# One inverse root for all blocks, attention stacks filled early, and a new order of ScalarE and VectorE work in the deep layers

## What was changed

In the norms, the statistics of all 32 blocks are taken first, one inverse root serves them all, and the scaled blocks have two buffers. In `prepare` every buffer is double as well, ScalarE writes the first bf16 part (VectorE did), the loops are unrolled, and GpSimd sets v and both stacks there; the queue fills the stacks of quads 0 and 1 during groups 4 to 7. The attention reads v where it lies, without the copy `v_cur`. In the deep layers ScalarE copies the turned k ahead of its squares of q, VectorE's deviation of the MLP stands between the rotation of q and that of k, and the taking over of the next layer's rotary tables stands later in its slot.

```diff
-    def vector(self, dve, t):
+    def scale(self, dve, t):
         n = self.GROUP
+        dve.wait_ge(self.turned, START + max(t - 1, 0))
         for k in range(n):
...
+            b = t * n + k
+            dve.tensor_scalar(self.xn[:, t % 2, k, :], self.x_all[:, b, :], self.mv[:, b, 0:1],
+                              self.root[:, 0, b:b + 1], ALU.subtract, ALU.mult).then_inc(self.normed, 1)
...
+def measure(ln, dve, lo, hi):
+    for k in range(lo, hi):
+        dve.bn_stats(ln.stats[:, k, :], ln.x_all[:, k, :]).then_inc(ln.stat_step, 1)
+
+
+def deviations(ln, dve):
+
+    dve.wait_ge(ln.stat_step, START + ln.blocks)
+    for k in range(ln.blocks):
+        dve.bn_aggr(ln.mv[:, k, :], ln.stats[:, k, :]).then_inc(ln.stat_step, 1)
+    dve.wait_ge(ln.stat_step, START + 2 * ln.blocks)
+    r = ln.root
+    inverse_root(dve, r[:, 0, :], r[:, 1, :], r[:, 2, :], r[:, 3, :], ln.mv[:, :, 1], 1e-5, ALU.add, ln.root_step, 0)
...
         @block.gpsimd
         def _(pool):
-            start_all(pool, sems + ln.sems)
+            start_all(pool, sems + ln.sems + stack_sems)
+            pool.memset(va[:, :, :, :], 1.0).then_inc(va_pad, 1)
+            pool.memset(kst[:, :, :, :], 1.0).then_inc(k_ones, 1)
+            pool.memset(qst[:, :, :, :], 0.0).then_inc(stacks_clear, 1)
+            pool.wait_ge(k_ones, START + 1)
+            pool.memset(kst[0:MROW, :, :, :], 0.0).then_inc(stacks_clear, 1)
...
+                if t == 4:
+                    sp.wait_ge(stacks_clear, START + 2)
+                if t >= 4:
+                    half = t % 2
+                    fill_stacks(sp, g, parts_d, bias_d, qst, kst, stacked, 0, t // 2 - 2, 10 * half, 10 + 10 * half)
...
-            ln.vector(dve, 0)
-            with dve.Fori(0, GROUPS - 1) as t:
-
-                ln.vector(dve, t + 1)
+            for b in range(B):
+                dve.wait_ge(x_in[b], START + 16)
+                measure(ln, dve, b * NB, (b + 1) * NB)
+            deviations(ln, dve)
+            ln.scale(dve, 0)
+            for t in range(GROUPS):
+                if t + 1 < GROUPS:
+                    ln.scale(dve, t + 1)
                 split_group(t)
-            split_group(GROUPS - 1)
...
@@ hand_over @@
-            with dve.Fori(0, g.B * PER) as t:
-                ln.vector(dve, t)
+            measure(ln, dve, 0, g.B * g.blocks)
+            deviations(ln, dve)
+            for t in range(GROUPS):
+                ln.scale(dve, t)
...
@@ causal_attention @@
-            pool.memset(kst[:, :, :, :], 1.0).then_inc(k_ones, 1)
-            pool.wait_ge(k_ones, START + 1)
-            pool.memset(kst[0:MROW, :, :, :], 0.0).then_inc(stacks_clear, 1)
...
-            dve.memset(qst[:, :, :, :], 0.0)
-            dve.memset(p_pv[:, :], 0.0).then_inc(stacks_clear, 1)
...
-                dve.tensor_copy(vc[:, :, :, :], va[:, bass.ds(b * NB, NB), :, :]).then_inc(v_cur, 1)
...
@@ deep_layers, ScalarE's slot @@
                 if body:
                     keep_qk(n, j, 0)
+                if body:
+                    keep_qk(n, j, 1)
                 if ahead:
                     square(na, ja, 0)
-                if body:
-                    keep_qk(n, j, 1)
-                    if j % 2:
-                        keep_halo(n, j)
+                if body and j % 2:
+                    keep_halo(n, j)
                 if ahead:
                     square(na, ja, 1)
...
@@ deep_layers, VectorE's slot @@
-                if feed and k == 1:
-                    mlp_deviation(M)
                 if ahead:
...
                     rotary(na, ja, 0)
+                if feed and k == 1:
+                    mlp_deviation(M)
+                if ahead:
                     rotary(na, ja, 1)
```

More of the change, by code:

```diff
@@ L68, with __init__ @@
     GROUP = 4
-    def __init__(self, nc, ctx, name, x_all, ident, turned_ps):
+    def __init__(self, nc, ctx, name, x_all, ident, turned_ps, blocks):
         def sb(part, shape):
@@ L79, in __init__ @@
         n = self.GROUP
[L80 to L83, removed]
+        self.x_all, self.ident, self.ps, self.blocks = x_all, ident, turned_ps, blocks
+        self.stats, self.mv = sb("stats", [P, blocks, 6]), sb("mv", [P, blocks, 2])
+        self.root = sb("root", [P, 4, blocks])
+        self.xn = sb("xn", [P, 2, n, P])
         self.stat_step, self.root_step = sem("stat_step"), sem("root_step")
         self.normed, self.turned = sem("normed"), sem("turned")
-        self.gate = sem("gate")
-    def vector(self, dve, t):
+    def scale(self, dve, t):
         n = self.GROUP
+        dve.wait_ge(self.turned, START + max(t - 1, 0))
         for k in range(n):
[L91 to L103, removed]
+            b = t * n + k
+            dve.tensor_scalar(self.xn[:, t % 2, k, :], self.x_all[:, b, :], self.mv[:, b, 0:1],
+                              self.root[:, 0, b:b + 1], ALU.subtract, ALU.mult).then_inc(self.normed, 1)
     def tensor(self, pe, t):
@@ L108, in tensor, with fill_stacks, prepare @@
         for k in range(n):
-            mm = pe.transpose(self.ps[:, k * P:(k + 1) * P], self.xn[:, k, :], self.ident[:, :])
+            mm = pe.transpose(self.ps[:, t % 2, k * P:(k + 1) * P], self.xn[:, t % 2, k, :], self.ident[:, :])
         mm.then_inc(self.turned, 1)
-def prepare(nc, g, x_all, va, ident, x, q_w, k_w, v_w, parts_d):
+def measure(ln, dve, lo, hi):
[8 more added lines that the diff above has]
+    inverse_root(dve, r[:, 0, :], r[:, 1, :], r[:, 2, :], r[:, 3, :], ln.mv[:, :, 1], 1e-5, ALU.add, ln.root_step, 0)
+def fill_stacks(sp, g, parts_d, bias_d, qst, kst, stacked, b, q, lo=0, hi=20):
+    HDA = g.a_hd
+    rows = 9 * HDA
+    n = 0
+    for a in range(3):
+        for c in range(3):
+            r = (a * 3 + c) * HDA
+            for st, i, part in ((qst, 0, a), (kst, 1, c)):
+                if lo <= n < hi:
+                    src = parts_d[b, i, part, 32 * q:32 * q + 32, :].rearrange("(h d) n -> d h n", d=HDA)
+                    sp.dma_start(st[r:r + HDA, q, :, :], src).then_inc(stacked[q], 16)
+                n += 1
+    for i, st in enumerate((qst, kst)):
+        if lo <= n < hi:
+            sp.dma_start(st[rows:rows + 12, q, :, :],
+                         bias_d[4 * q:4 * q + 4, i, :, :].rearrange("h r n -> r h n")).then_inc(stacked[q], 16)
+        n += 1
+def prepare(nc, g, x_all, va, ident, x, q_w, k_w, v_w, parts_d, bias_d, qst, kst, stack_sems):
     B, L, D = g.B, g.L, g.D
@@ L119, in prepare @@
     PER = L // GT
+    NB = L // P
+    MROW = 96
+    k_ones, stacks_clear, stacked = stack_sems[0], stack_sems[1], stack_sems[2:]
     ctx = ExitStack()
@@ L134, in prepare @@
         w = sb("w_qkv_a", [P, 3, D])
-        xnT = sb("xnT", [P, GT])
-        qkf = sb("qkf", [P, 2, GT])
+        xnT = sb("xnT", [P, 2, GT])
+        qkf = sb("qkf", [P, 2, 2, GT])
         rest = sb("rest", [P, 2, GT])
[L138 to L142, removed]
+        parts = sb("parts", [P, 2, 2, 3, GT], BF16)
+        p_turn = ps("p_turn", [P, 2, GT])
+        p_qk = ps("p_qk", [P, 2, 2, GT])
+        p_v = ps("p_v", [P, 2, GT])
+        x_in = [sem(f"x_in{b}") for b in range(B)]
         w_in = sem("a_w_in")
@@ L150, in prepare @@
         split = sem("split_step")
-        stored = sem("parts_stored")
-        ln = TokenNorm(nc, ctx, "ln_a", x_all, ident, p_turn)
+        stored = [sem(f"parts_stored{i}") for i in range(2)]
+        ln = TokenNorm(nc, ctx, "ln_a", x_all, ident, p_turn, B * NB)
         block = ctx.enter_context(nc.Block())
@@ L161, in _ @@
             for b in range(B):
-                n = L // P
-                sp.dma_start(x_all[:, b * n:(b + 1) * n, :], x[b].rearrange("(k p) d -> p k d", p=P)).then_inc(x_in, 16)
+                sp.dma_start(x_all[:, b * NB:(b + 1) * NB, :], x[b].rearrange("(k p) d -> p k d", p=P)).then_inc(x_in[b], 16)
             for i, t in enumerate((q_w, k_w, v_w)):
                 sp.dma_start(w[:, i, :], t).then_inc(w_in, 16)
[L166 to L173, removed]
+            for t in range(GROUPS):
+                b, h = t // PER, t % PER
+                if t >= 2:
+                    sp.wait_ge(stored[t % 2], START + 32 * (t // 2))
+                sp.wait_ge(split, START + 6 * (t + 1))
+                for i in range(2):
+                    sp.dma_start(parts_d[b, i, :, :, h * GT:(h + 1) * GT].rearrange("s p n -> p s n"),
+                                 parts[:, t % 2, i, :, :]).then_inc(stored[t % 2], 16)
+                if t == 4:
[3 more added lines that the diff above has]
+                    fill_stacks(sp, g, parts_d, bias_d, qst, kst, stacked, 0, t // 2 - 2, 10 * half, 10 + 10 * half)
+            for i in range(2):
+                sp.wait_ge(stored[i], START + 16 * GROUPS)
         @block.tensor
@@ L177, in _ @@
             pe.wait_ge(w_in, START + 48)
-            with pe.Fori(0, GROUPS) as t:
+            for t in range(GROUPS):
+                if t >= 2:
+                    pe.wait_ge(xnT_ok, START + t - 1)
                 ln.tensor(pe, t)
```

(134 more changed lines are left out.)

## The program it belongs to

```python
x = L0_attn_x                                   # (4, 1024, 128)
x = x + _L0_attn_ref(_layernorm(x), q_w, k_w, v_w, o_w)
x = x + _L0_ffn_ref(_layernorm(x), Wqkv, q_scale, k_scale, Wo, ln_g, ln_b, W1, b1, W2, b2)

# _L0_ffn_ref
for i in range(6):
    x = attn_layer(shift_tokens(x), Wqkv[i], q_scale[i], k_scale[i], Wo[i]) + x
    x = ffn_layer(shift_tokens(x), ln_g[i], ln_b[i], W1[i], b1[i], W2[i], b2[i]) + x

# attn_layer
qkv = x @ Wqkv                                  # 128 -> 3 * 1024
q = l2norm(q) * qs;  k = l2norm(k) * ksc
q = q * cos * scale + rotate_half(q) * sin * scale
k = k * cos / scale + rotate_half(k) * sin / scale
out = local_attention(q, k, v)                  # each block of 32 sees itself and the one before
```

## The kernel as it stood

| what | before |
|---|---|
| time, median of 3 runs | 4280.57 us |
| the profiled execution's own time | 4279.11 us |
| span of the profile | 4277.3 us |
| busy: PE, PEld, DVE, ACT, POOL | 89%, 63%, 75%, 62%, 52% |
| first scores matmul of `causal_attention` starts at | 149.74 us |
| first operation of `hand_over` on VectorE starts at | 835.15 us |
| last copy of `hand_over` on ScalarE starts at | 874.56 us |
| first projection of the deep layers starts at | 902.38 us |
| PE busy in 1000 to 2000, 2000 to 3000, 3000 to 4000 us | 951.79, 953.47, 951.80 us |
| VectorE busy in the same stretches | 798.78, 796.07, 801.29 us |

### One profiled run, no edit

How to read it: one execution, slowest core, us unless ns; L and a number is a source line. 1 busy time by engine, 2 the same in 40 slices (tenths; PEclk the granted TensorE clock), 3 DMA queues, 4 the chain that set the end, 5 groups by cost and what they waited for, 6 DMA issues and landing times. The chain is left out here.

```text
span 4277.3 us, 154300 instructions
## 1 busy us (share of the span) xinstructions
PE 3796.9 (89%) x66640; PEld 2679.7 (63%) x66640; DVE 3200.2 (75%) x6075; ACT 2633.1 (62%) x4625; POOL 2213.9 (52%) x1128
## 2 busy tenths in 40 slices
PE   4488888649999999999999999999999999999997
PEld 2134333337777677776767767777767777677774
DVE  7466666457888787887878877788877887778874
ACT  2045444436677666767666666667676676667664
POOL 0200000046666666666666666666766667666662
PEclk7599999969999999999999999999999999999998
DMA  2322321013222222221232212321213222122222
GB/s 85 52 36 31 40 34 21 21 50 84 52 56 52 52 74 65 54 52 49 52 84 59 52 49 52 84 58 51 52 49 87 54 54 52 49 53 55 52 52 72
DMA packets 161064, 233.62 MB, mean 55 GB/s; under 512 B 43158, under 2 KB 69396, under 8 KB 158612
## 3 DMA queue, kind: packets, MB, share of 16 engines
q1 hardware_dynamic: 160404, 223.89, 21.6%
HBM read 49.31 MB, written 10.49 MB: 14 GB/s over the span
## 5 line engine op out<-in xcount | busy, mean ns | idle before, releaser
L1580 POOL TENSOR_TENSOR byc<-byc,bys 128x1024 f32<-128x1024 f32 x384 | 913.0, 2378 | 492.1 <-DVE byc L1393 488.7
L1587 POOL TENSOR_TENSOR qkr<-byc,rn 128x1024 f32<-128x1024 f32 x384 | 722.4, 1902 | 316.1 <-DVE rn L648 316.1
L566 DVE TENSOR_REDUCE mx<-p_max 128x1 f32<-128x512 f32 (+3 forms) x768 | 393.8, 553 | 207.1 <-PE p_max L416 165.3
L1022 PEld LDWEIGHTS ptr<-pT,v_win 64*64 64x64 f32 x18432 | 394.5, 135 | 218.0 <-issue 217.4
L1596 POOL TENSOR_TENSOR pr<-pr,rsum 128x1024 f32<-128x1024 f32 x192 | 365.5, 1904 | 301.2 <-DVE rsum L1439 301.2
L1603 POOL TENSOR_TENSOR xs_lo<-h_t,xs_hi 64x512 fp32r<-64x512 f32 x96 | 112.6, 1173 | 773.7 <-ACT xs_hi L1260 769.9
L553 ACT ACTIVATE p_t<-p_exp 128x1024 f32<-128x1024 f32 (+1 forms) x320 | 291.6, 937 | 348.7 <-PE p_exp L442 184.8
L1400 DVE TENSOR_REDUCE ss<-sq 128x16 f32<-128x1024 f32 x384 | 448.7, 1210 | 0.9 <-ACT sq L1171 0.9
L1022 PE MATMUL ptr<-pT,v_win 64*64 64x32 f32 x18432 | 438.0, 221 | 3.2 <-issue 3.0
L1033 PEld LDWEIGHTS psc<-oT,wo_s 128*128 128x128 f32 x3072 | 373.4, 195 | 84.6 <-issue 83.8
L1183 ACT ACTIVATE qT<-ptr 128x512 f32<-128x512 f32 x384 | 209.0, 596 | 333.9 <-PE ptr L962 325.2
(11 more groups left out here) (160 smaller groups left out, 8649.8 us busy)
## 6 DMA issues: line engine op xcount, KB each, us to landing
v_win<-v_s SPq DMA_DIRECT2D x768, 128.0 KB
v_win<-v_s SPq DMA_DIRECT2D x768, 64.0 KB
q_stack<-qk_parts SPq DMA_DIRECT2D x144, 64.0 KB
k_stack<-qk_parts SPq DMA_DIRECT2D x144, 64.0 KB
wqkv_in<-in_L_ffn_Wqkv SPq DMA_DIRECT2D x6, 1536.0 KB
qk_parts<-parts SPq DMA_DIRECT2D x16, 384.0 KB, 2.9
rot_next<-c_rotary SPq DMA_DIRECT2D x6, 1024.0 KB
fs<-h_t SPq DMA_DIRECT2D x48, 128.0 KB, 2.3
```

Of the source, the lines that this page charges most:

```text
L566: dve.tensor_reduce(mx[:, c0 // 512, h, I:I + 1], p_max[:, n % 2, 0:c1 - c0], X, ALU.max)\
L1022: mm = pe.matmul(ptr[64 * s:64 * s + 64, a, pp * P + W * r:pp * P + W * r + W], v, pT[at:at + 64, s, pp, W * r:W * r + W], start=True, sto ...
L1580: pool.tensor_tensor(byc[:, j % 2, part, :], byc[:, j % 2, part, :], bys[:, part, :], ALU.add).then_inc(added, 1)
L1587: pool.tensor_tensor(qkr[:, part, :].rearrange("p (h s d) -> p h s d", s=2, d=HALF), byc[:, j % 2, part, :].rearrange("p (s h d) -> p h s ...
```

## Expected

Stages run one after the other, so opening, hand-over and deep layers (bounded by TensorE, 95% busy) each set the end: 52 + 16 + 87 = 155 us off 4281 gives about 4126 us, range 4070 to 4185 us.

## Measured

Slower: a run takes 0.97% more time than it did.

The changed kernel takes 4319.67 us (median of four runs) against 4277.88 us before: the ratio is 1.0097, with a 95% interval of 1.0078 to 1.0116. It is slower by 42 us, about 1%, which is clear of the noise, and 194 us above the forecast. One of the four executions of the last experiment ("GpSimd's addition waits") took 7895.82 us, nearly twice the others, for a reason that nothing on record shows; the time given for it is the median of the other three.

What follows compares the result with a forecast made beforehand.

Steps and rivals of the forecast that it cites:

- moving the deviation behind the rotation of q: Deep layers: with copying k first, it removes waits such as 1.07 us for kT; 87 us gain for both.
- The waits for kT: Deep layers: turning the probabilities waits 1.07 us for kT; such waits total some 109 us, of which 87 are gained.
- such short waits that come back: Deep layers: squares, sums, norms and probability copies up to 1.1 us later, partly returning as new waits; 22 us allowed.
- The opening: Before the attention: memsets and most first fills run beside `prepare`; first scores matmul at about 97 us, 52 us less.
- the danger, that the memsets hold VectorE up: Opening: about 45 us of GpSimd memsets run beside VectorE's first work and may hold it up.
- The hand-over: Before the deep layers: one root for all cuts eight cycles from 38 us to about 22 us, 16 us less.
- The forecast's case for a slower kernel: Later squares and norms cost 0.5 us net in 192 slots (96 us), memsets cancel `prepare`'s gain; about 4360 us, chance 0.03.

Runs made afterwards that it cites:

- the last experiment: The changed kernel with GpSimd's first add waiting, in slots with a deviation, until VectorE's deviation is done; VectorE's order unchanged: 4173.18 us, ratio 0.9764 to the kernel before.

## Afterwards

### Why the prediction was wrong

**The main cause.** In each deep-layer slot that carries it (48 of 192, one block of 128 tokens each), the change put the MLP's deviation behind the rotation of q, at the moment when that rotation releases GpSimd's addition of 2.37 us. The second product of the deviation, four elements per partition with both inputs in SBUF, was then held until the addition ended: 2.36 us in place of 0.16, in 47 of 48 slots. The rotation of k, the sums, the norms and the scores' maxima all stand behind it on VectorE. TensorE then stood still for up to 2.1 us at a time for the rotation of k, and in 22 of the 48 slots its granted clock fell to 0.50 (1.2 GHz) for some microseconds. So the median slot with the deviation grew from 17.26 to 19.57 us and the deep layers from 3374.9 to 3466.4 us. Two runs show it. With the deviation put back in front of both rotations the kernel took 4173 us in place of 4320, and with VectorE's order kept and only GpSimd's addition made to wait it took 4173 us as well, with the product at 0.16 us and no fall of the clock in these slots. Against this last kernel the slots with the deviation of the changed one are 142 us longer in sum: about 105 us is the hold and about 37 us the slower clock behind it.

The Trainium skill has this rule: "SBUF — State Buffer", section "Who interferes with whom", says that a VectorE instruction with two SBUF inputs contends with a GpSimd instruction that reads SBUF, that their shared ports are an exclusive lock, and that the issue order decides which of the two is blocked. The trace agrees: the product was issued 0.03 us behind the addition and ended with it.

**The step that failed.** The forecast took "moving the deviation behind the rotation of q" to be free: it counted the wait that goes (1.07 us for the copy of the turned k, kT) and put at nothing what GpSimd does at that moment. The runs showed 2.36 us there in place of 0.16, in 47 of 48 slots. The wait did go. In the kernel before, the deviation ran at the seam between two slots. Its first product met the end of another GpSimd instruction there, the scaling of the probabilities, and lost about 0.5 us (646 ns median); the rest ran with GpSimd idle:

```profile
2053.46 1.91 POOL L1596 TENSOR_TENSOR pr<-pr,rsum 128x1024 f32<-128x1024 f32 x1
...
2054.67 0.71 DVE L644 TENSOR_TENSOR mroot<-mroot 128x4 f32<-128x4 f32 x1
...
2055.42 0.16 DVE L646 TENSOR_TENSOR mroot<-mroot 128x4 f32<-128x4 f32 x1
```

Both sides of the collision could be read before the change: the page lists 384 additions of 2378 ns that the rotation releases, and these rows show a product of four elements that ends with a GpSimd instruction.

**The waits for kT were over-valued.** The forecast took 87 of 109 us for copying k ahead of the squares of q and for moving the deviation. The waits for kT were indeed 103 us over the stretch from 900 to 4200 us, and they vanished. But with the collision out of the way the deep layers are only 43 us shorter than in the old order, and some 26 us of that are the five slots in which the next layer's weights are taken over, where the later copying of those weights and of the rotary tables brought it. That leaves about 17 us for the order of k in all other slots. With the deviation left in its new place, putting k behind the squares of q again made the deep layers 19 us longer (3485.6 against 3466.4), which agrees. Two things took the rest. TensorE arrived earlier at the output projection and waited there for the copied values (57.7 us in place of 8.9). That fits a slot whose end is set by the chain through VectorE's sums, norms and maxima and not by the turning of the probabilities, but no run tested this. And the later squares of q made the slots with the mean and variance 0.42 us longer. The forecast had named such short waits that come back, and took 22 us for them.

**The opening was over-valued, in part for the same reason.** The forecast let the first scores matmul start at 97 us, 52 us earlier; it starts at 121.07, 29 us earlier. It named the danger, that the memsets hold VectorE up, and gave it too little. The tensor_scalar instructions of the norm lasted 6.08, 13.69 and 11.69 us under the memsets, nearly the whole time from 18.74 to 52.3 us, and TensorE's first turn of the norm came at 53.05 us in place of 19.59. Behind that, the last group lost 9.03 us to a store that shares its queue with the new fills of the stacks. No run left out either one, so how the missing 24 us divide between them stays open.

**The hand-over was right.** It was forecast at 16 us for one root in place of eight, and the stretch from its first statistics to its last copy fell from 39.4 to 21.4 us: 18 us. The attention between gave 8 us more (685.4 to 677.2), which the forecast did not have and no run explains.

**The sum.** Forecast: 52 + 16 + 87 = 155 us faster. Measured in the spans: 29 + 18 + 8 - 1 = 54 us gained ahead of the deep layers and 91.5 us lost in them. With the early stages alone changed and the deep layers as before, the kernel took 4210.72 us, 65 us less than before. The forecast's case for a slower kernel put 0.5 us on every slot, by the later squares and norms. That its size over all slots came close (91.5 us / 192 = 0.48) is luck, for the mechanism was another: 2.31 us in a quarter of the slots, the hold and the clock behind it, and the later squares alone cost no more than 0.44 us in another quarter.

### What to carry to other kernels

When an instruction is moved on one engine, look at what the other engines run at the new moment, and above all at what the instruction in front of it releases: a tiny VectorE operation between two SBUF tensors, put right behind the one that starts a long GpSimd operation, can cost the length of that operation. Such a hold is not in the list of waits; it is found as an instruction whose median is many times its least time and whose end coincides with the end of a GpSimd instruction. What it makes TensorE wait can cost a second time, by a fall of the granted clock, so the granted clock of the slots belongs in the comparison. And a wait that is taken from the fullest engine is worth only what is left until the next chain ends in the same slot.

### What the runs showed of the hardware

- Which VectorE instructions are held depends on where they read. While GpSimd's addition ran, the product of two SBUF tensors was held (2.36 us for four elements), but the rotations, which read one input from PSUM, took their usual 0.68 us, and the sums of the squares, which have one input, 1.22 us, against 1.21 us without an addition.
- GpSimd's memsets held tensor_scalar instructions in the opening (13.69 us for 32 elements, 0.18 without a memset), but not a product of two SBUF tensors, which took 0.19 us during a memset of 13.80 us. The Trainium skill ("SBUF — State Buffer", section "Who interferes with whom") says that an instruction with two SBUF inputs contends only with a GpSimd instruction that reads SBUF, not with one that only writes, and that tensor_scalar can contend; the trace agrees with both.
- The slots with the deviation show what a fall of the clock costs. In 22 of 48 in the changed kernel the granted clock went from 1.00 to 0.50 (1.2 GHz), in one of them 1.5 us after TensorE had stood still for 1.77 us. Against the kernel in which GpSimd's addition was made to wait for the deviation, where the clock fell in none of them, these slots were 3.89 us longer and the 26 others 2.19 us.
- A wait added to GpSimd made the kernel 146 us faster. GpSimd's addition began about 1.5 us later, and the kernel was as fast as with the deviation in front (4173 us each): the next step on GpSimd, the scaling by the norms, still waited for the norms (308.9 us of idle time ahead of it, in 182 of its instructions).
